# Scaling up of the quantised gated tiles 0 to 6 on GpSimd in place of VectorE

### What does this kernel compute?

```python
def _L0_ffn_ref(x, w_gate, w_up, w_down):
    def fp4_quant_dequant(x):                  # BLOCK = 16 along the last dim
        xb = x.reshape(shape[:-1] + (shape[-1] // BLOCK, BLOCK))
        scale = jnp.max(jnp.abs(xb), axis=-1, keepdims=True) / 6.0
        scale = jnp.maximum(scale, jnp.float32(1e-12))
        xn = xb / scale
        idx = jnp.searchsorted(_MID, jnp.abs(xn))
        q = _GRID[idx] * jnp.sign(xn) * scale
        return q.reshape(shape)
    def fp4_linear(x, w):
        xq = fp4_quant_dequant(x)
        wq = fp4_quant_dequant(w)
        return jnp.einsum('bsk,nk->bsn', xq, wq)
    gate = fp4_linear(x, w_gate)               # 128 -> 352
    y = fp4_linear(x, w_up)
    h = jax.nn.silu(gate) * y
    return fp4_linear(h, w_down)               # 352 -> 128

x = L0_attn_x                                  # 16 x 512 x 128, float32
x = x + _layernorm(_L0_attn_ref(_layernorm(x), ...))   # linear attention, two norms, relu FFN
x = x + _layernorm(_L0_ffn_ref(_layernorm(x), w_gate, w_up, w_down))
```

### Which lines change?

The function h_scale_up, which multiplies the rounded tile (128 x 352, float32) by its block scales (22 per row, each spread over 16 columns), moves from VectorE's list to GpSimd's for tiles 0 to 6. In VectorE's list the seven calls are gone and all else keeps its order. In GpSimd's list they stand between the last roots: the one of tile 0 after root(3, 4), that of tile 1 after root(3, 5), and those of tiles 2 to 6 after root6(0) to root6(4). On GpSimd the step also waits for the block scales, and for tile 0 for the zeroing of hq's padding.

```diff
@@ gpsimd
+            def blocks(ap):
+                return ap.rearrange("p (b w) -> p b w", w=FP4_BLOCK)
+
+            def spread(ap, n):
+                return ap.unsqueeze(2).to_broadcast([P, n, FP4_BLOCK])
+
+            def h_scale_up(k):
+                pool.wait_ge(h_neg_ready, k + 1)
+                pool.wait_ge(h_scale_ready, k + 1)
+                if k == 0:
+                    pool.wait_ge(hq_padded, 1)
+                pool.tensor_tensor(blocks(hq[k][:, 0:I]), blocks(h_neg[k]), spread(h_scale[k], HB),
+                                   ALU.mult).then_inc(hq_ready, 1)
...
             root(3, 4)
+            h_scale_up(0)
             root(3, 5)
+            h_scale_up(1)
             root6(0)
+            h_scale_up(2)
             root6(1)
+            h_scale_up(3)
             root6(2)
+            h_scale_up(4)
             root6(3)
+            h_scale_up(5)
             root6(4)
+            h_scale_up(6)
             root6(5)
@@ vector
-            def h_scale_up(k):
-                dve.wait_ge(h_neg_ready, k + 1)
-                nc.vector.tensor_tensor(blocks(hq[k][:, 0:I]), blocks(h_neg[k]), spread(h_scale[k], HB),
-                                        ALU.mult).then_inc(hq_ready, 1)
...
             h_minus_grid(0)
             v_minus_grid(2)
-            h_scale_up(0)
             v_scale_up(2)
...
             h_invert(2)
-            h_scale_up(1)
             h_scale_down(2)
...
             v_minus_grid(3)
-            h_scale_up(2)
             v_scale_up(3)
...
             h_scale_down(4)
-            h_scale_up(3)
             gated(6)
...
             h_max(6)
-            h_scale_up(4)
             h_block_scale(6)
...
             h_scale_down(6)
-            h_scale_up(5)
             gated(7)
...
             h_block_scale(7)
-            h_scale_up(6)
             h_invert(7)
```

### Where does the old version spend its time?

The page is one execution under the profiler, slowest core; times in us unless marked ns, Lnnn a source line. Parts: engine busy times, 40 slices in busy tenths (PEclk is TensorE's granted clock), DMA queues, the critical chain, the costliest instruction groups (busy, mean ns, idle before and its releaser), DMA issues.

```text
span 84.6 us, 1588 instructions; the slowest of 8 cores (82.4 to 84.6 us)
## 1 busy us (share of the span) xinstructions
PE 69.8 (82%) x447; PEld 54.5 (64%) x447; DVE 69.4 (82%) x277; ACT 54.7 (65%) x170; POOL 29.0 (34%) x78
## 2 busy tenths in 40 slices
PE   4942999799999999999689897958997899875810
PEld 2721899599898999989559354546554646664600
DVE  3048788999895997698796999999999999999320
ACT  0920256666599447999999876685764676756640
POOL 5507440003105054297184164050405040444330
PEclk9999579999999999999999999999999999999996
DMA  0998710000000000000000000000000000003311
GB/s 10 288 163 232 232 37 0 0 0 8 0 0 0 0 4 12 0 0 0 0 0 0 4 0 0 8 0 0 0 0 0 0 0 0 0 0 93 93 37 33
DMA packets 2486, 2.65 MB, mean 31 GB/s; under 512 B 415, under 2 KB 2094, under 8 KB 2478
## 3 DMA queue, kind: packets, MB, share of 16 engines
q1 hardware_dynamic: 2304, 2.28, 10.1%
q10 hardware_dynamic: 174, 0.27, 0.9%
HBM read 2.03 MB, written 0.52 MB: 30 GB/s over the span
## 4 chain that ended last, share of the span: by engine, by line
PE 48%; DVE 23%; ACT 14%; DMA 5%; issue 4%; POOL 2%; POOLq 1%; ACTq 1%; DVEq 0%
PE bank L612 13%; PE bank L603 7%; PE bank L808 7%; PE bank L727 6%; DMA bias_f<-in_bias_rows 5%; PE bank L687 3%; DVE silu L1232 3%; PE bank L607 2%; ACT h_abs L359 2%; ACT c L355 2%; DVE h_amax L1236 2%; PE bank L673 2%; PE bank L662 2%; ACT hT L351 2%; PE bank L841 2%
## 5 line engine op out<-in xcount | busy, mean ns | idle before, releaser
L299 POOL TENSOR_TENSOR rstd<-var_eps,minus_half 128x2 f32<-128x2 f32 x20 | 14.7, 735 | 1.6
L841 PE MATMUL bank<-ones 128*128 128x256 bf16 x74 | 13.2, 316 | 1.2 <-DVE ones L1285 1.2
L292 POOL TENSOR_TENSOR var_eps<-mean_var_,eps_ln 128x2 f32<-128x2 f32 x12 | 2.9, 241 | 25.7 <-DVE mean_var_ L1016 25.7
L841 PEld LDWEIGHTS bank<-ones 128*128 128x128 bf16 x74 | 8.3, 113 | 4.0 <-DVE ones L1285 1.2
L727 PE MATMUL bank<-x1T,w_ff 128*128 128x256 f32 x32 | 9.2, 390 | 1.1 <-ACT x1T L412 0.7
L808 PE MATMUL bank<-wdT,hT 128*128 128x129 f32 (+1 forms) x48 | 7.4, 290 | 2.4 <-ACT hT L351 1.4
L808 PEld LDWEIGHTS bank<-wdT,hT 128*128 128x128 f32 (+1 forms) x48 | 6.0, 190 | 5.1 <-ACT hT L351 4.8
L612 PE MATMUL bank<-w_ff,hidT 128*128 128x128 f32 x64 | 9.0, 276 | 0.0
L417 ACT ACTIVATE hidT<-bank,col 128x256 f32<-128x256 f32 x16 | 7.2, 468 | 2.4 <-PE bank L727 2.4
L612 PEld LDWEIGHTS bank<-w_ff,hidT 128*128 128x128 f32 x64 | 8.5, 191 | 0.3
L304 POOL TENSOR_SCALAR var_eps<-squares 128x1 f32<-128x1 f32 x8 | 2.1, 262 | 17.1 <-ACT h_abs L359 17.1
(11 more groups left out here) (130 smaller groups left out, 188.1 us busy)
## 6 DMA issues: line engine op xcount, KB each, us to landing
w_rows<-in_w_fp SPq DMA_DIRECT2D x1, 560.0 KB, 7.7
x_in<-in_x SPq DMA_DIRECT2D x4, 128.0 KB, 4.7
w_ff<-in_w_ffn SPq DMA_DIRECT2D x1, 512.0 KB, 8.2
out_y<-c SPq DMA_DIRECT2D x8, 64.0 KB, 1.7
w_at<-in_w_attn ACTq DMA_DIRECT2D x1, 256.0 KB, 3.4
row<-in_rows SPq DMA_DIRECT2D x1, 128.0 KB, 8.1
bias_f<-in_bias_rows ACTq DMA_DIRECT2D x1, 7.5 KB, 4.5
col<-in_cols SPq DMA_DIRECT2D x1, 3.0 KB, 7.4
```

What stands on the lines that cost most here:

```text
L299: pool.tensor_tensor(of_group(rstd[n], g), of_group(var_eps[n], g), minus_half[:, :], ALU.pow).then_inc(rstd_ready[n], 1)
L841: nc.tensor.matmul(busy_bank[:, 0:GN], ones3[:, 0:P], ones3[:, :], start=True, stop=True)
```

### How long did it take before?

| what | us |
|---|---|
| median of 3 runs | 86.09 (85.53 to 86.12) |
| the profiled execution, its own time | 86.4 |
| its span, slowest core (core 4) | 84.6 |
| spans of the 8 cores | 82.4 to 84.6 |
| PE busy | 69.8 (82%) |
| VectorE busy | 69.4 (82%) |
| ScalarE busy | 54.7 (65%) |
| GpSimd busy | 29.0 (34%) |
| chain that ended last: PE, VectorE, ScalarE, GpSimd | 48%, 23%, 14%, 2% of the span |

### What did the forecast say?

VectorE was taken as the bound until tile 2, then product, ScalarE and copy; about 0.3 us lost by tile 2, 0.4 to 0.6 at tiles 5 and 6 each, a little between: 1.3 to 1.8; predicted 87.8 us, 86.3 to 89.5.

### Faster or slower?

Run time went up by 2.0%.

| | before | after |
|---|---|---|
| median of the runs | 86.11 us (85.53 to 86.21) | 88.52 us (87.28 to 88.76) |
| ratio | | 1.0201, 95% interval 1.0121 to 1.0281 |
| spans of the 8 cores in the profiled execution | 82.4 to 84.6 us | 84.1 to 86.7 us |
| VectorE busy (slowest core) | 69.4 us | 69.7 us |
| GpSimd busy (slowest core) | 29.0 us | 34.6 us |

The account below looks back on a forecast made before the run.

Parts of the forecast that it names:

- holding off: Five GpSimd scalings against VectorE's two-SBUF-input instructions: each costs VectorE up to 0.9 instead of 0.44 us, time 88.5 to 89.5; chance 40%.
- The bound and the missing gain: Gated tiles: VectorE bounds until tile 2; three scalings could win at most 1.3 us, four fall off the chain.
- GpSimd's duration: One scaling of 352 columns with two inputs on GpSimd: perhaps 0.9 us, against VectorE's 0.44 us.
- The stalled root: Tile 0's scaling pushes the next root to end near 57.9 us; VectorE, which took it at 57.49, stalls.
- the sum: Whole change: nothing won by tile 2, losses there and at tiles 3 to 6, together 1.3 to 1.8 us slower.
- Tiles 5 and 6: Late gated tiles: scalings stand behind GpSimd's roots, losing 0.4 to 0.6 us at each of the two tiles.

### Why was the prediction right in direction and size, and which terms were not?

Distances below are counted within one core, from the start of VectorE's second rounding step of tile 0, the last step that stands ahead of the first moved scaling. All eight cores of either kernel agree in them within 0.03 us.

**The main cause.** While GpSimd runs a scaling of 128x352, a VectorE instruction with two SBUF inputs beside it is stopped for about 0.6 us, more than the 0.44 us that VectorE is spared by the move of one scaling. Such instructions lasted 0.89 and 1.01 us instead of 0.41 and 0.51. It is shown by a pair of runs of the old kernel. With seven extra GpSimd multiplications of 128x352 that nobody reads, VectorE's instructions beside them took 1.10 us instead of 0.51, and the last residual came at 29.80 us instead of 27.10 on the four cores whose PE clock did not fall beside them (the whole kernel was 3.5% slower). With seven extra GpSimd powers of two columns, which occupy GpSimd about as long, they stayed at 0.52, the last residual came at 27.37 us, and the time was 1.0003 of before. This pair does not tell GpSimd's reading from its writing. The second cause is the order of GpSimd's list, where scalings and the norms' roots wait for each other. With tile 5's scaling moved ahead of the root of tile 3 and tile 6's ahead of that of tile 4, the last down product came back by 0.64 us, from 25.98 to 25.34 us (24.49 in the old kernel).

The account, on each core: 1.49 us in all up to the last down product.

- Up to VectorE's step that takes the last root ahead of the gated tiles (the one of group 3, which normalises the gated part's input): +0.41 us (2.71 against 2.30). The chain of waits after runs here through GpSimd: tile 0's scaling at 56.32 us, the root behind it at 57.63 to 58.32, VectorE's step at 58.43. VectorE was spared 0.44 us and was stopped for 0.60 (from group 2's rounding step at 56.15 to the block maxima of group 3 at 57.42 it needs 1.27 us, where 0.34 + 0.33 do undisturbed), and then still started that step 0.25 us later than its list alone would have let it. So this first stop adds nothing by itself: it only fills time that VectorE would have waited for the root.
- From there to the second rounding step of tile 2: +0.27 us. VectorE is spared 0.38 us by tile 1's scaling and stopped for 0.62: from the reciprocal of tile 2's block scales to the product with up of tile 3 it needs 1.25 us (60.17 to 61.42), where 0.63 do (0.20 + 0.43). Here the chain is VectorE's, and the stop counts in full.
- Up to the turning of tile 2: another +0.20 us, as GpSimd takes 0.90 us for the block. That makes +0.88 us.
- Tiles 3 and 4: nothing more (the down product of tile 4 is 0.86 us late).
- Tile 5: about +0.6 us by the root ahead of its scaling. Tile 6: nothing.

What the holding off is worth in the first 0.88 us is an estimate from these rows. Without it tile 0's scaling would take 0.79 instead of 0.90 us and the root come 0.11 us earlier, the 0.62 us would be gone, and tile 2's scaling would take 0.79: 0.30 - 0.38 + 0.03 + 0.09, so tile 2 would be turned within 0.1 us of before. No run shows this by itself.

**The bound and the missing gain: right.** The prediction said that three of the seven scalings lie ahead of the hand-over to the PE and that the other four are taken off an engine that the chain no longer asks for. With only tiles 0 to 2 moved the distance to the last residual grew by 0.86 us, with only tiles 3 to 6 by 0.66, and neither gained anything.

**GpSimd's duration: right.** It was put at 0.9 us, from one-input passes of 0.30 and 0.20 us; it is 0.79 us undisturbed and 0.90 to 1.09 beside VectorE instructions with two SBUF inputs. The Trainium skill, GPSIMD Engine Reference, section Performance versus the Vector engine, has a two-input add of 2048 columns at 1.96 times VectorE's duration; here, with 352 columns, it is 0.79 against 0.52 us, 1.5 times, so less than that.

**The stalled root: right.** The prediction had tile 0's scaling push the next root to end near 57.9 us, where VectorE had taken it at 57.49, so 0.41 us late, with the first saving gone. VectorE's step came 0.41 us late. Part of that is luck: the root took 0.69 us, not 0.85, but its input step took 0.36 and not 0.26 us. With the powers in GpSimd's list, which delay the same root, VectorE's step came 0.25 us late and the whole kernel 0.27.

**Holding off: named, but left out of the sum.** It was given a 40% chance and a price of 88.5 to 89.5 us. It happens, and the stop of 0.62 us at tile 1's scaling is the term that the sum lacked: the loss up to tile 2 was put at 0.3 us and is 0.88. The price of one collision was too high, though: it was put at up to 0.9 us and is 0.6. VectorE is held only from when it wants to start, and it goes on 0.13 us before GpSimd's instruction ends in the trace (the stopped instruction of 1.01 us ends at 61.50, and its own 0.51 us leave 60.99, against 61.12). Nor do all collisions lengthen the chain: the first is hidden behind the root, and the one beside tile 2's scaling falls after the hand-over to the PE. The Trainium skill, SBUF — State Buffer, section Who interferes with whom, says that a VectorE instruction with two SBUF inputs contends with a GpSimd instruction that reads SBUF, and that the one that starts first keeps the pair; the traces agree that the later one is held, in both directions (VectorE 1.01 us instead of 0.51 when GpSimd was first, GpSimd's scaling at 74.44 us 1.09 instead of 0.79 when a VectorE instruction with two inputs had started 0.09 us before it).

**Tiles 5 and 6: half right.** 0.4 to 0.6 us was forecast at each. Tile 5 cost 0.6 us (0.64 came back when its scaling was put ahead of the root). Tile 6's scaling stood behind its root as forecast (it ran from 76.54 us, and its turning came 1.6 us late), but the down product of tile 6 was no later than that of tile 5 already was (1.50 us each): in the old kernel too it waited for ScalarE's work on tile 5 (the last piece of ScalarE in the chain before ends at 77.41 us, 0.09 us ahead of it), and that gave room.

**The sum.** 1.3 to 1.8 us were forecast, and 1.49 us is found in the traces; but this closeness is luck, by two errors that cancel: 0.6 us too little up to tile 2, where the holding off was left out, and about as much too much at tile 6 and in between. The ratio of the times, 1.0201, stands for 1.7 us with an interval of 1.0 to 2.4; the 1.49 us lie inside it.

### What carries over to other kernels?

Ask of an offload to GpSimd not only whether GpSimd has time (it was busy 34% here), but what VectorE runs beside it. If VectorE's next instruction reads two SBUF operands, it can stand still for most of GpSimd's instruction: 0.6 us beside one of 128x352 float32 here, and a saving of 0.44 us turned into a loss. A reduction beside it kept its duration here; for an instruction that reads PSUM no run shows what happens. Count only the stops on the chain: one that falls where VectorE would have waited anyway costs nothing. And a long instruction in the list of an engine that also makes small results for others delays them (0.41 us at a root here) and is delayed by them (0.6 us at tile 5): put it where its own input is ready first and the next small result is not needed yet.

### What did the runs show of the hardware that was not expected?

- One-input VectorE instructions are not all free of it. A tensor_scalar of 22 columns started at 71.92 us beside GpSimd's scaling (71.54 to 72.33) and lasted 0.43 us instead of 0.17, ending within 0.02 us of it, while the tensor_reduce of 352 columns before it kept its 0.51 us. The Trainium skill, SBUF — State Buffer, section Who interferes with whom, names tensor_scalar among the operations that can enter a two-port mode and so contend, and tensor_reduce among those that never do on trn2; this one pair of rows agrees.
- GpSimd gives way as well, even when it reads only two columns: with seven extra powers of two columns in its list, one that takes 0.70 us undisturbed took 1.04 beside VectorE's scaling, which itself kept 0.46 us.
- The price is in VectorE's busy time, not in its idle time: beside GpSimd's scaling an instruction's own duration doubles (0.89 and 1.01 us instead of 0.41 and 0.51). Over the span VectorE had 69.7 us of busy time after and 69.4 before, with seven instructions fewer. A busy share that stays the same when work is taken away is the sign to look for.
